# Softmax denominators by a product with a 92x128 block of ones, and reciprocals by exp(-ln) with a Newton step

**Profile.** How to read it: one execution, slowest core, us unless ns; L and a number is a source line. 1 busy time by engine, 2 the same in 40 slices (tenths; PEclk the granted TensorE clock), 3 DMA queues, 4 the chain that set the end, 5 groups by cost and what they waited for, 6 DMA issues and landing times. The chain is left out here.

```text
span 2175.7 us, 37789 instructions
## 1 busy us (share of the span) xinstructions
PE 1989.5 (91%) x12417; PEld 1722.3 (79%) x12417; DVE 1250.6 (57%) x2597; ACT 900.0 (41%) x1694; POOL 459.3 (21%) x804
## 2 busy tenths in 40 slices
PE   5997699999999999999999995999969999999960
PEld 4875588888888888888888875988768998999850
DVE  4997355555555555555555553545256676667635
ACT  2453233333343333333333332422156666666620
POOL 2555111111111111111101102212622111211126
PEclk9998799999999999999999995999979999999985
DMA  4343412111111011111110105562087777777738
GB/s 116 128 144 111 144 35 68 61 41 67 36 66 67 34 67 64 38 67 48 53 67 34 67 6 155 166 204 66 20 251 223 231 227 229 222 232 227 229 98 265
DMA packets 149023, 254.21 MB, mean 117 GB/s; under 512 B 43808, under 2 KB 97184, under 8 KB 143856
## 3 DMA queue, kind: packets, MB, share of 16 engines
q1 hardware_dynamic: 125840, 197.86, 28.7%
q0 software_dynamic: 14496, 40.03, 6.9%
q10 hardware_dynamic: 8640, 15.73, 1.9%
HBM read 201.55 MB, written 52.01 MB: 117 GB/s over the span
## 5 line engine op out<-in xcount | busy, mean ns | idle before, releaser
L613 POOL TENSOR_TENSOR rs<-var,aminus_half 128x4 f32<-128x4 f32 (+2 forms) x128 | 129.1, 1009 | 935.7 <-DVE var L916 935.7
L730 PE MATMUL proj_ps<-aw_hi,hn 128*128 (+2 forms) x768 | 248.9, 406 | 19.4 <-DVE aw_lo L899 16.9
L730 PE MATMUL proj_ps<-aw_hi,o_t 128*128 (+3 forms) x768 | 250.8, 408 | 2.3 <-DVE o_t L951 2.3
L1830 PE MATMUL egu_ps<-ext_hi,ew_hi 128*128 128x256 f32 x840 | 239.0, 285 | 4.0 <-DVE ext_lo L1893 4.0
L1830 PE MATMUL egu_ps<-ext_hi,ew_lo 128*128 128x256 f32 x840 | 235.7, 281 | 0.0
L1830 PE MATMUL egu_ps<-ext_lo,ew_hi 128*128 128x256 f32 x840 | 235.6, 280 | 0.0
L730 PE MATMUL kv_ps<-aw_hi,hn 128*92 (+1 forms) x1024 | 191.9, 285 | 3.9 <-DVE aw_lo L899 3.9
L730 PEld LDWEIGHTS proj_ps<-aw_hi,hn 128*128 128x128 f32 (+1 forms) x768 | 136.7, 187 | 47.1 <-issue 20.7
L1830 PEld LDWEIGHTS egu_ps<-ext_hi,ew_hi 128*128 128x128 f32 x840 | 159.0, 189 | 15.1 <-issue 10.6
L1878 DVE TENSOR_TENSOR ew_lo<-eraw,ew_hi 128x896 fp32r<-128x896 f32 x120 | 130.7, 1089 | 64.5 <-ACT ew_hi L1764 64.5
L730 PEld LDWEIGHTS proj_ps<-aw_hi,o_t 128*128 128x128 f32 (+1 forms) x768 | 134.9, 185 | 33.6 <-DVE o_t L951 2.6
(11 more groups left out here) (216 smaller groups left out, 4804.8 us busy)
## 6 DMA issues: line engine op xcount, KB each, us to landing
hn<-normed_t SPq DMA_DIRECT2D x32, 1472.0 KB, 7.1
eraw<-in_L_ffn_w SPq DMA_DIRECT2D x120, 224.0 KB, 2.9
eraw<-in_L_ffn_w SPq DMA_DIRECT2D x120, 192.0 KB, 3.3
eraw<-in_L_ffn_w SPq DMA_DIRECT2D x90, 256.0 KB, 3.6
routed_out<-y ACTq DMA_DIRECT2D x60, 256.0 KB, 3.3
sxt<-normed_t SPq DMA_DIRECT2D x8, 1472.0 KB, 7.7
normed_t<-ht POOLq DMA_DIRECT2D x16, 512.0 KB, 4.0
normed_t<-fht SPq DMA_DIRECT2D x16, 512.0 KB, 4.1
```

The source lines that it names most:

```text
L613: pool.tensor_tensor(rs[0:R, s, :], var[0:R, s, :], minus_half[0:R, :], ALU.pow)\
L730: mm = pe.matmul(out, lhs, rhs, start=start and n == 0, stop=stop and n == len(pairs) - 1)
L1830: mm = pe.matmul(gu_ps[:, m, k, :], lhs, rhs[:, i, c, :], start=c == 0 and q == 0, stop=c == KC - 1 and q == 2)
```

**Old kernel.**

- time, median of 3 runs: 2173.93 us (2173.14 to 2176.99)
- span of the profiled execution: 2175.7 us (its own time is not recorded apart from the span)
- mean granted TensorE clock: 0.955 of full speed
- TensorE busy, matmuls: 1989.5 us, 91% of the span
- VectorE busy: 1250.6 us, 57%
- ScalarE busy: 900.0 us, 41%
- GpSimd busy: 459.3 us, 21%
- attention stage, 800 to 1200 us: TensorE 397.8, VectorE 220.6, ScalarE 155.0 us busy of 400, clock 1.00

**Computes.**

```python
q = qk_norm(jnp.einsum('btc,chd->bthd', x_q, Wq))   # 16 heads of 128
k = qk_norm(jnp.einsum('btc,chd->bthd', x_q, Wk))   # 4 heads, each for 4 query heads
v = jnp.einsum('btc,chd->bthd', x_q, Wv)
logits = jnp.einsum('bqhd,bkhd->bhqk', q, k) / sqrt(128)
attn = jax.nn.softmax(logits, axis=-1)              # over the 23 tokens of a sequence
out = jnp.einsum('bhqk,bkhd->bqhd', attn, v).reshape(B, T, -1)
h = h + out @ Wo
```

**Patch.** The block `ones` is 92x128 and is now the stationary operand: two products, one with the high and one with the low part of the probabilities, put each denominator on all 128 partitions, in 368 columns of `den_ps`. The eight small products, VectorE's reciprocal of 92x4 and the four transposes of `spread` go, and with them the split of the keys', values' and query products around `spread`. ScalarE takes the logarithm of the denominators and the exponential of its negative, r. VectorE makes the Newton step r(2 - dr) in two instructions (with the sign turned) and divides with the third, which turns the sign back. The denominators of a group wait for the first Newton instruction of the group before (`den_used`), and the attended products for its division (`o_norm_ready`), where both waited for the division. A table set for ScalarE is named at the start.

```diff
@@ -471,8 +471,9 @@
         o_t = sb("o_t", [P, 2, REP, WT], F32R)
         ident_b = sb("ident_b", [GT, GT], BF16)
         mask = sb("mask", [GT, REP, GT], BF16)
-        ones = sb("ones", [GT, 2], F32R)
-        rden_col = sb("rden_col", [GT, REP])
+        ones = sb("ones", [GT, P], F32R)
+        log_den = sb("log_den", [P, REP * GT])
+        correction = sb("correction", [P, REP * GT])
         kv_ps = ctx.enter_context(nc.psum_tensor("kv_ps", [P, GPW, 2 * HD], F32))
         proj_ps = ctx.enter_context(nc.psum_tensor("proj_ps", [P, 2, DIM], F32))
         turn_ps = ctx.enter_context(nc.psum_tensor("turn_ps", [P, 2, DIM], F32))
@@ -505,9 +506,10 @@
         p_lo_done = sem("p_lo_done")
         pv_done = sem("pv_done")
         den_done = sem("den_done")
+        log_done = sem("log_done")
+        rden_rough = sem("rden_rough")
+        den_used = sem("den_used")
         rden_ready = sem("rden_ready")
-        rden_spread = sem("rden_spread")
-        rden_taken = sem("rden_taken")
         o_norm_ready = sem("o_norm_ready")
         o_hi_done = sem("o_hi_done")
         o_lo_done = sem("o_lo_done")
@@ -616,6 +618,7 @@
 
         @block.scalar
         def _(act):
+            act.preload_act_table_set("natural_log_exp_and_others")
             for n, (c, half) in enumerate(FIRST_PARTS):
                 cols = slice(half * WPART, half * WPART + WPART)
                 act.wait_ge(first_in[n % RAWS], 32 * (n // RAWS + 1))
@@ -657,11 +660,13 @@
                     act.wait_ge(normalised, 4 * f + K + 1)
                     act.copy(v[:, 0], kv_ps[0:GT, :, HD:2 * HD]).then_inc(v_hi_done, 1)
 
-                def take_reciprocals(g):
-                    act.wait_ge(rden_spread, 4 * r + g + 1)
+                def rough_reciprocals(g):
+                    act.wait_ge(den_done, 4 * r + g + 1)
+                    act.activation(log_den[:], den_ps[:, 0:REP * GT], ACT.Ln).then_inc(log_done, 1)
                     if g or not first_step(rear):
-                        act.wait_ge(o_norm_ready, 4 * r + g)
-                    act.copy(rden[:], den_ps[:, 0:REP * GT]).then_inc(rden_taken, 1)
+                        act.wait_ge(rden_ready, 4 * r + g)
+                    act.wait_ge(log_done, 4 * r + g + 1)
+                    act.activation(rden[:], log_den[:], ACT.Exp, scale=-1.0).then_inc(rden_rough, 1)
 
                 def out_high(g):
                     act.wait_ge(o_norm_ready, 4 * r + g + 1)
@@ -689,21 +694,21 @@
                     square(0)
                 if rear:
                     exponent(2)
-                    take_reciprocals(0)
+                    rough_reciprocals(0)
                     out_high(0)
                     exponent(3)
-                    take_reciprocals(1)
+                    rough_reciprocals(1)
                     out_high(1)
                 if front:
                     square(K)
                 if rear:
-                    take_reciprocals(2)
+                    rough_reciprocals(2)
                     out_high(2)
                 if front:
                     square(2)
                     turned_high(0)
                 if rear:
-                    take_reciprocals(3)
+                    rough_reciprocals(3)
                     out_high(3)
                 if front:
                     square(3)
@@ -800,24 +805,13 @@
                     if g == 0:
                         pe.wait_ge(v_lo_done, r + 1)
                     if g or not first_step(rear):
+                        pe.wait_ge(den_used, 4 * r + g)
+                    hi, lo = p_hi[:, g % 2, :], p_lo[:, g % 2, :]
+                    products(den_ps[:, 0:REP * GT], ((ones[:], hi), (ones[:], lo)), True, True).then_inc(den_done, 1)
+                    if g or not first_step(rear):
                         pe.wait_ge(o_norm_ready, 4 * r + g)
-                    hi, lo = p_hi[:, g % 2, :], p_lo[:, g % 2, :]
-
-                    for n in range(REP):
-                        head = slice(n * GT, n * GT + GT)
-                        mm = products(den_ps[0:GT, REP * GT + 2 * n:REP * GT + 2 * n + 2],
-                                      ((hi[:, head], ones[:]), (lo[:, head], ones[:])), True, True)
-                    mm.then_inc(den_done, 1)
                     products(o_ps[:, 0:REP * GT], ((v[:, 0, g, :], hi), (v[:, 0, g, :], lo), (v[:, 1, g, :], hi)),
                              True, True).then_inc(pv_done, 1)
-
-                def spread(g):
-
-                    pe.wait_ge(rden_ready, 4 * r + g + 1)
-                    for n in range(REP):
-                        mm = pe.transpose(den_ps[:, n * GT:n * GT + GT],
-                                          rden_col[:, n:n + 1].broadcast_to([GT, P]), ident[0:GT, 0:GT])
-                    mm.then_inc(rden_spread, 1)
 
                 def output(j):
                     R = ROWS[j]
@@ -841,41 +835,26 @@
                     scores(1)
                 if front:
                     query(0)
-
                 if rear:
                     attended(0)
                     scores(2)
                 if front:
-                    keys_values(0, range(0, 1))
-                if rear:
-                    spread(0)
-                if front:
-                    keys_values(0, range(1, KC))
+                    keys_values(0)
                     keys_values(1)
                 if rear:
                     attended(1)
                     scores(3)
                 if front:
-                    keys_values(2, range(0, 1))
-                if rear:
-                    spread(1)
-                if front:
-                    keys_values(2, range(1, KC))
+                    keys_values(2)
                     keys_values(3)
                 if rear:
                     attended(2)
                 if front:
-                    query(1, range(0, 2))
-                if rear:
-                    spread(2)
-                if front:
-                    query(1, range(2, KC))
+                    query(1)
                 if rear:
                     attended(3)
                 if front:
                     turn(0)
-                if rear:
-                    spread(3)
                 if front:
                     query(2)
                     turn(K)
@@ -932,18 +911,19 @@
                     dve.tensor_tensor(v[:, 1], kv_ps[0:GT, :, HD:2 * HD], v[:, 0].bitcast(F32), ALU.subtract)\
                         .then_inc(v_lo_done, 1)
 
-                def reciprocals(g):
-                    dve.wait_ge(den_done, 4 * r + g + 1)
-                    if g or not first_step(rear):
-                        dve.wait_ge(rden_spread, 4 * r + g)
-                    dve.reciprocal(rden_col[:], den_ps[0:GT, REP * GT:REP * GT + 2 * REP:2]).then_inc(rden_ready, 1)
-
                 def divide(g):
+
+                    dve.wait_ge(rden_rough, 4 * r + g + 1)
+                    dve.tensor_tensor(correction[:], den_ps[:, 0:REP * GT], rden[:], ALU.mult).then_inc(den_used, 1)
+                    dve.wait_ge(den_used, 4 * r + g + 1)
+                    dve.scalar_tensor_tensor(correction[:], correction[:], 2.0, rden[:], ALU.subtract, ALU.mult)\
+                        .then_inc(rden_ready, 1)
+                    dve.wait_ge(rden_ready, 4 * r + g + 1)
                     dve.wait_ge(pv_done, 4 * r + g + 1)
-                    dve.wait_ge(rden_taken, 4 * r + g + 1)
                     if g or not first_step(rear):
                         dve.wait_ge(o_lo_done, 4 * r + g)
-                    dve.tensor_tensor(o_norm[:], o_ps[:, 0:REP * GT], rden[:], ALU.mult).then_inc(o_norm_ready, 1)
+                    dve.scalar_tensor_tensor(o_norm[:], correction[:], -1.0, o_ps[:, 0:REP * GT], ALU.mult, ALU.mult)\
+                        .then_inc(o_norm_ready, 1)
 
                 def out_low(g):
                     dve.wait_ge(o_hi_done, 4 * r + g + 1)
@@ -975,22 +955,17 @@
                     probs_low(1)
                 if front:
                     sums(0)
-                if rear:
-                    reciprocals(0)
                 if front:
                     normalise(0)
                 if rear:
                     probs_low(2)
                     divide(0)
                     out_low(0)
-                    reciprocals(1)
                     probs_low(3)
                     divide(1)
                     out_low(1)
                 if front:
                     sums(K)
-                if rear:
-                    reciprocals(2)
                 if front:
                     normalise(K)
                 if rear:
@@ -998,8 +973,6 @@
                     out_low(2)
                 if front:
                     sums(2)
-                if rear:
-                    reciprocals(3)
                 if front:
                     normalise(2)
                 if rear:
```

**Outcome.** New time over old: 1.0592, so slower.

The kernel became slower: 2303.26 us (median of 4 runs, 2301.27 to 2304.70) against 2174.18 us (median of 4), a ratio of 1.0592 with a 95% interval of 1.0577 to 1.0607. That is 129 us more.

What follows compares the result with a forecast made beforehand. The prediction took TensorE's fixed order, waiting for late softmax divisions, as the limit: 0.6 + 2.8 less 0.3, about 3.1 us a step, times 32 steps about 97 us slower; forecast 2268 us, range 2215 to 2310.

Steps and rivals of the forecast that it cites:

- TensorE is freed of about 90 us: Attention stage, TensorE: denominator products and spread go, two 368-column products come; about 0.7 us per group, 128 groups, 90 us.
- The division grows by about 1.65 us: Softmax division: ScalarE's copy becomes Ln and Exp, VectorE's one multiply becomes three in series; with hand-overs about 1.65 us added.
- The first two distances between the attended products of the groups grow by about 0.3 us each: Groups 1 and 2: 1.46 us of room, about 0.7 taken by faster TensorE, so each comes about 0.3 us later.
- the stretch from the third group's attended product to the output product from 9.16 to about 12.0 us: Behind group 2: no room, normalise already waits 1.03 us for GpSimd; two late divisions in series lengthen 9.16 to about 12.0 us.
- The sum, about 3.1 us a step: Per step: 0.6 + 2.8, less 0.3 for shorter first denominators, about 3.1 us; times 32 steps about 97 us slower.
- It is the place in the chain that counts: Attention stage: TensorE's order has no spare work behind the softmax division, so a later division becomes a TensorE wait.
- Ln and Exp as part of the growth: Division's path on ScalarE: one 0.46 us copy becomes Ln and Exp, counted within the about 1.65 us added.
- The strongest way to the other side: Engines run ahead, longer division hides behind keys, values and query products, TensorE keeps 90 us: 2084 us; chance of faster 0.10.

**Why the prediction was right in its direction and short in its size.**

The main cause: the Newton step puts two more VectorE instructions, 1.14 us, in series into each of the four divisions of a step (a step is one window of 368 tokens, in four groups; the stage has 32 steps), and TensorE's fixed order has no other work to do while it waits for them. Without the Newton step alone the changed kernel took 2125.75 us, 49 us less than before and 177.5 us less than with it. Four times 1.14 us is 4.6 us a step, and that is the difference of the steps (36.4 us at the full clock with it, 31.85 us without); in 32 steps this is 147 us, and the other 30 are a lower TensorE clock, below. The kernel before took 2298.81 us when nothing but two such instructions were put into its division.

- *TensorE is freed of about 90 us.* Right. With no reciprocal at all a step takes 31.6 us, 1.25 of them waiting, so TensorE's own work is 30.4 us where it was 33.2: 2.8 us, times 32 steps 90 us. The kernel without the Newton step kept 49 us of this; most of the rest went into a wait of 1.24 us a step ahead of the first product of the output projection (the output product).
- *The division grows by about 1.65 us.* Right in size: in the second of the four groups from 1.12 us (copy and multiply) to 2.79 us (Ln, Exp, three VectorE instructions), 1.67 us more. But it is the one group in which VectorE waits for Exp (0.44 us). In the other three of that step Exp has ended before VectorE comes to the division, by 1.7 us in the third, and there only the two VectorE instructions lengthen the chain.
- *The first two distances between the attended products of the groups grow by about 0.3 us each, the stretch from the third group's attended product to the output product from 9.16 to about 12.0 us.* Right: from 4.98 us to 5.38 and 5.28, and to 12.0 or 12.1 us, by turns. The 0.3 us does not follow from the prediction's own figures: 1.65 us more, in 1.46 us of room, comes 0.2 us late.
- *The sum, about 3.1 us a step.* Right: a step at the full clock went from 33.2 to 36.4 us. Times 32 it is 99 us, not the 97 that the prediction wrote down, and its forecast of 2268 us adds 94; the slip is small beside the rest.
- *It is the place in the chain that counts.* Right, and it could be told from load. With the two instructions per group set where VectorE waits anyway, on data that nobody needs, VectorE did about as much in each step as in the change, and the kernel took 2146.03 us. With the change's own instructions in an order that puts two of the four Newton steps into VectorE's waits for GpSimd, it took 2202.38 us.
- *Ln and Exp as part of the growth.* By themselves they cost little: without the Newton step, taking out Ln and Exp as well saved another 8.3 us. Beside a Newton step it was not tried, but there too they stand in the chain of one group only. ScalarE's Exp starts 0.09 us behind Ln. The Trainium skill (ScalarE: Activation LUTs, "Table sets: the hidden batching unit") says that one set, natural_log_exp_and_others, holds both functions, so that going from one to the other needs no load; the trace agrees, with that 0.09 us between them.
- *What the sum left out: a term for the clock.* The forecast was 2268 us, 94 us more than before; measured were 129. With the wait ahead of the output product filled by products whose result is not used, the changed kernel took 2270.07 us, 33 us less, of which about 30 are the clock's. In 20 of 30 steps the granted clock fell to 0.5 behind a wait of about 2.4 us, and these steps took 1.5 us longer. The Trainium skill (TensorE: Matmul & The Clock Gate, "Part 1: The HAM clock gate") says: "the default state is throttled, and activity releases the throttle". The trace agrees for these steps: 0.51 behind the wait, 1.00 again behind 3.5 us of products. That the measured time still lies in the forecast range, 7 us below its upper end of 2310, is in part luck: the prediction gave no reason for that end and did not speak of the clock.
- *The strongest way to the other side, 2084 us with the division hidden behind the products of keys, values and queries.* That did not happen, and even with no reciprocal at all the kernel took 2117.41 us: ahead of the output product there is still a wait of 1.25 us for the last division, behind normalise.

**What to carry to other kernels.**

Where a bound engine runs in a fixed order, taking work from it pays only if the work that replaces it on other engines does not lengthen the chain that the bound engine waits for: count the room between the end of that chain and the instruction that needs it, group by group, before counting freed time. Work that has to be in such a chain can often be started earlier, in a wait that its engine has anyway: the same instructions in another order took 101 us less here (though still 28 us more than the kernel before). And where a change makes TensorE wait, look at the granted clock behind the wait: it can add to the wait's own length.

**What the runs showed of the hardware that was not expected.**

TensorE's clock did not follow the length of the wait ahead of it. In the changed kernel the granted clock was 0.51 for 3.5 us behind one wait of 2.35 us, and behind the next, of 2.45 us, it stayed at 1.00. In the runs in which the only large wait of a step was 1.2 to 1.6 us, ahead of the output product (without the Newton step, without any reciprocal, and with two VectorE instructions off the chain), it was 1.00 over the whole stretch from 400 to 1200 us. But in the kernel before with two more instructions in its division no wait was longer than 1.1 us, and yet the clock fell in about half of the steps: in one of them waits of 0.67, 0.28 and 1.02 us came about 5.5 us apart, the last ended at 911.17 us, and the clock was 0.57 from 913 to 917 us. There it cost only 0.2 to 0.4 us a step, because the slower products ran where TensorE would have waited for the output product anyway. What tells one case from the other was not tried.
